# Layer normalisation and low-rank products of token groups 1 to 3 moved into the first three pipeline steps, and some semaphore waits of the steps left out

## The chip, the core and the metric

The kernel runs on one NeuronCore of a Trainium2 chip. All engines work on the same core: TensorE (PE), VectorE (DVE), ScalarE (ACT), GpSimd (POOL), and SyncE (SP), which issues the transfers. The metric is the time on the device of one execution, in microseconds (us), as the median of several runs; smaller is better. All data are fp32.

## What is computed

One transformer layer on x of shape (8, 256, 256): attention with a gated recurrence, then a feed-forward part with 4-bit weights, each behind a layer normalisation and with a residual. The part that the change concerns:

```python
def short_conv(x, w):                     # 4 taps over time, then silu
    ...
def _L0_attn_ref(hidden_states, ...):     # h = layernorm(x); H = 16 heads of 128
    q = short_conv(h @ Wq, cq)
    k = short_conv(h @ Wk, ck)
    v = short_conv(h @ Wv, cv)
    w = l2norm(rs(short_conv(h @ Ww, cv), M))
    g = jax.nn.log_sigmoid(h @ Wf1 @ Wf2)
    beta = jax.nn.sigmoid(h @ Wb)
    o = gsa2_scan(q, k, v, w, g, beta)    # two states per head, 256 tokens, softmax between
    gate = rs(h @ Wg1 @ Wg2 + bg2, DV)
    o = o * rsqrt(mean(o * o, -1) + EPS) * norm_w * jax.nn.sigmoid(gate)
    return o.reshape(...) @ Wo
x = x + _L0_attn_ref(_layernorm(x), ...)
x = x + _L0_ffn_ref(_layernorm(x), ...)
```

## The kernel before

The 2048 tokens are four groups of 512 (two sequences of 256). A group with a head is a tile: 16 x 4 = 64 tiles. The recurrence of a tile is computed by doubling in eight levels.

**Prologue.** For each of the four groups, one unrolled and three in a loop, DVE forms statistics and scales (L129 to L144), POOL takes the power -1/2 (L151), PE transposes into two banks (L160), ACT copies to normT (L177, L178), PE multiplies by Wf1 and Wg1 (L898) and ACT copies the results to f1T and g1T (L716 to L724). Then PE forms beta for all groups and heads in 64 products (L905), and ACT takes one sigmoid over them (L730). POOL builds masks after its four powers (L439 to L467). PE waits for beta's sigmoid (L908) before its first step.

**Steps.** `run` (L362 and on) gives every engine the same sequence: four unrolled steps for head 0, a loop over heads 1 to 15 with four steps in its body, and three steps at the end. A step works on four tiles at different stages: a (newest: projections, taps, own products), b (levels of the scores), c (mixing with the softmax weights), d (output projection). Within a step each engine has its own written order, and only semaphores order the engines. On PE (L913 and on): transposes of the scores of c (L989), V projection of b, Wf2 product, W projection of a (L923), K projection, gate product; then for each level k = 0 to 7 score (L960), turn (L945), mix (L979), with the Q projection behind k = 1, the transposes of w behind k = 2, of v behind k = 3, and the own products (L1067) behind k = 6. On DVE (L551 and on): V taps of b (L566), W taps of a, then per level the product (`score`, L577 and L582), the addition (L591), `mix` (L603), with the K and Q taps between them, then the scores. On ACT (L733 and on): `tap` (L761) and `silu` (L774), `keep_half` (L751), `turned` (L782), and the pieces between them. On POOL (L469 and on): `grow` (L483, L486), `cut` (L494), `eP` (L503), `rho` (L532, L537).

**Counts.** In unrolled steps a wait compares a semaphore with a constant; in the loop with a register that is computed from the head's number. The counts of a tile are 7 on some semaphores (keep_done, decay_done, source_done, add_done) and 8 on others.

Of the kernel before, what the change touches and what calls it, by code (L numbers as in the profile page):

```python
# [31 lines left out]
P = 128  # L32
# [53 lines left out]
def layer_kernel(nc, x, Wq, Wk, Wv, Ww, cq, ck, cv, Wf1, Wf2, Wb, Wg1, Wg2, bg2, norm_w, Wo,  # L86
                 gate_W, gate_s, up_W, up_s, down_W, down_s, out):
    ctx = ExitStack()
    with ctx:
# [24 lines left out]
        class Norm:  # L114
# [10 lines left out]
            def vector_group(self, dve, g, first=None, rest=None):  # L125
                if first is not None:
                    dve.wait_ge(first if isinstance(g, int) else rest, 16)
# [3 lines left out]
                for c in range(NC):  # L131
# [5 lines left out]
                                  ).then_inc(self.var_ready, 1)  # L137
                dve.wait_ge(self.rstd_ready, g + 1)
# [7 lines left out]
            def vector(self, dve, first=None, rest=None):  # L146
                first_then_loop(dve, lambda g: self.vector_group(dve, g, first, rest))
# [15 lines left out]
            def tensor(self, pe, banks, then=None):  # L163
                def group(g):
                    at_least(pe, self.norm_done, g * KT)
                    for k in range(KT):
                        self.turn(pe, banks[k], g, k)
                    if then is not None:
                        then(g)
# [14 lines left out]
            def scalar(self, act, banks, then=None, mirrored=False):  # L184
                def group(g):
                    for k in range(KT):
                        self.copy_group(act, banks[k], g, k, mirrored)
                    if then is not None:
                        then(g)
# [8 lines left out]
def attention(nc, sem, norm, args):  # L198
# [5 lines left out]
    with ctx:  # L204
# [23 lines left out]
        normw = sb("normw", [P, 1])  # L228

# [61 lines left out]
        beta_full = sem("beta_full")  # L291
# [29 lines left out]
        def moved(i, k):  # L321

            return walk(scan[:, i.u, :], 0, (2 ** (k + 1), TT // 2 ** (k + 1)), (TT + 2 ** k, 2), (1, 2 ** k))

# [35 lines left out]

        def run(engine_step):
# [11 lines left out]
        with nc.Block() as block:  # L373

            @block.sync
            def _(sp):
                sp.dma_start(resid[:, 0:NC, :], x_v[:, 0:NC, :]).then_inc(x_first, 16)
                sp.dma_start(resid[:, NC:, :], x_v[:, NC:, :]).then_inc(x_rest, 16)
                sp.dma_start(conv[:, 0, 0:HID].rearrange("p (k c) -> p k c", k=KT),
                             Wf1.rearrange("(k p) c -> p k c", p=P)).then_inc(const_in, 16)  # L380
                sp.dma_start(conv[:, 1, 0:HID].rearrange("p (k c) -> p k c", k=KT),
                             Wg1.rearrange("(k p) c -> p k c", p=P)).then_inc(const_in, 16)
                sp.dma_start(conv[:, 2, 0:KT * H].rearrange("p (k c) -> p k c", k=KT),
# [45 lines left out]
            def _(pool):  # L429
# [7 lines left out]
                norm.pool(pool)  # L437
# [4 lines left out]
                same = halves[:, 0, :, 0:P]  # L442
# [26 lines left out]
                def step(pool, a, b, c, d):  # L469
                    def grow(i, k):  # L470
# [5 lines left out]
                        at_least(pool, keep_done, i.times(7, k + 1))  # L476
                        if k == 0:
                            at_least(pool, tok_full, i.times(1, 1))
                        else:
                            at_least(pool, decay_done, i.times(7, k))  # L480
                            at_least(pool, source_done, i.times(7, k))
# [3 lines left out]
                                           ).then_inc(decay_done, 1)  # L485
# [905 lines left out]
```

## Time and profile before

| | us |
|---|---|
| median of 3 runs | 2529.15 (2529.08 to 2532.68) |
| the profiled execution | 2530.07 |
| its span in the profile | 2528.4 |
| start of step 0 on PE | 45.73 |
| PE, DVE, ACT, POOL busy | 2161.5, 1852.5, 1654.5, 1444.5 |

The profile is of one execution. Its page gives for each engine the busy time and its share of the span; the timeline lists instructions in order of time, with what ended the idle time ahead of each; the windows view gives, for a stretch of time, the busy time of an engine and the clock that PE was granted, as a share of full speed; the DMA view lists the queues, q14 and q8 those that fetch instructions. The span lies 1.67 us inside the execution's time. The loop of attention steps runs from some 157 us to some 2060 us, the feed-forward part after it.

### The profile page before, as it was taken

To read this page: it belongs to the slowest core of one execution; us is meant where nothing else is said; L and a number is where in the kernel's file an instruction comes from. 1 tells how busy PE (TensorE), PEld (TensorE's weight loads), DVE (VectorE), ACT (ScalarE), POOL (GpSimd) and SP (SyncE) were. 2 spreads that over 40 slices of the span, in tenths; PEclk is the share of its full clock that TensorE was granted. 3 is DMA by queue.
4 is the path that set the end of the run, shared out by engine and by line. 5 is a ranking of instruction groups with operands and counts; after the bars stand their busy time and mean duration, and the time that the engine had idled before them with its cause. 6 is when DMAs were issued, how large, how long until landed. Compare 5 with 4: busy or idle time off the path is not lost. (4 is left out here: it accounts for less than half of the span.)

```text
span 2528.4 us, 48369 instructions
## 1 busy us (share of the span) xinstructions
PE 2161.5 (85%) x11776; PEld 1594.1 (63%) x11776; DVE 1852.5 (73%) x4684; ACT 1654.5 (65%) x3946; POOL 1444.5 (57%) x1780
## 2 busy tenths in 40 slices
PE   6788888888888888888888888888888884889999
PEld 4566666666666666666666666666666663555555
DVE  3688888888888888888888888888888885641121
ACT  3777777777777777777777777777777762321111
POOL 2667676666666667676767676767666662110000
PEclk9899999999999999999999999999999996899999
DMA  1000000000000000000000000000000002000000
GB/s 51 1 11 5 11 4 10 4 10 4 10 4 10 4 11 4 11 4 11 4 11 4 11 4 11 4 11 4 11 4 11 4 1 53 1 9 1 8 9 9
DMA packets 50610, 22.43 MB, mean 9 GB/s; under 512 B 18656, under 2 KB 50144, under 8 KB 50400
## 3 DMA queue, kind: packets, MB, share of 16 engines
q1 hardware_dynamic: 50400, 20.55, 3.1%
q14 instruction: 191, 1.56, 0.2%
q8 instruction: 19, 0.31, 0.1%
HBM read 18.44 MB, written 2.10 MB: 8 GB/s over the span
## 5 line engine op out<-in xcount | busy, mean ns | idle before, releaser
L566 DVE SCALAR_TENSOR_TENSOR conv<-pj,taps,conv 128x510 f32<-128x510 f32 (+2 forms) x768 | 577.5, 752 | 79.5 <-ACT conv L761 65.1
L483 POOL TENSOR_TENSOR scan<-halves,scan 128x256 f32<-128x256 f32 x448 | 332.6, 742 | 407.2 <-ACT halves L751 407.2
L960 PE MATMUL xb<-a_lev,lT 128*128 128x128 f32 x1792 | 301.5, 291 | 169.3 <-issue 122.3
L960 PEld LDWEIGHTS xb<-a_lev,lT 128*128 128x128 f32 x1792 | 240.6, 191 | 293.6 <-ACT lT L782 146.9
L928 PE MATMUL pj<-normT,w_in 128*128 128x512 f32 x768 | 372.0, 607 | 41.2 <-DVE conv L566 39.3
L494 POOL TENSOR_TENSOR a_lev<-a_own,masks 128x768 f32<-128x768 f32 (+1 forms) x128 | 264.5, 2086 | 229.5 <-DVE a_own L708 229.5
L503 POOL TENSOR_TENSOR eP<-eT,halves 128x256 f32<-128x256 f32 x448 | 348.2, 783 | 0.2 <-ACT eT L791 0.2
L979 PE MATMUL xb<-eP,halves 128*128 128x128 f32 x1792 | 294.2, 287 | 45.4 <-POOL eP L503 27.3
L486 POOL TENSOR_TENSOR scan<-halves 128x256 f32<-128x256 f32 x448 | 310.3, 693 | 0.0
L751 ACT ACTIVATE halves<-scan 128x512 f32<-128x512 f32 x448 | 298.5, 666 | 1.0 <-POOL scan L486 1.0
L603 DVE COPY_PREDICATED mix_own<-masks,xb 128x256 f32<-128x256 uint32 x448 | 271.1, 605 | 24.1 <-PE xb L979 21.4
L979 PEld LDWEIGHTS xb<-eP,halves 128*128 128x128 f32 x1792 | 237.0, 192 | 79.9 <-DVE mix_own L603 54.2
L761 ACT ACTIVATE conv<-pj,taps 128x512 f32<-128x512 f32 x256 | 173.3, 683 | 161.3 <-PE pj L928 95.5
L582 DVE TENSOR_TENSOR part<-xb,halves 128x256 f32<-128x256 f32 x384 | 160.4, 418 | 92.0 <-PE xb L960 74.4
L928 PEld LDWEIGHTS pj<-normT,w_in 128*128 128x128 f32 x768 | 132.0, 192 | 150.6 <-issue 100.1
L1250 DVE TENSOR_TENSOR inter<-gelu,ffn 128x512 f32<-128x512 f32 x64 | 43.9, 687 | 247.0 <-PE ffn L1333 210.1
L591 DVE TENSOR_TENSOR sT<-sT,part 128x256 f32<-128x256 f32 x448 | 217.6, 486 | 6.6
L782 ACT ACTIVATE lT<-lb 128x256 f32<-128x256 f32 x512 | 193.3, 377 | 40.3 <-PE lb L945 26.8
L1295 ACT ACTIVATE gelu<-ffn 128x512 f32<-128x512 f32 x64 | 38.1, 595 | 237.8 <-PE ffn L1323 237.8
L945 PE MATMUL lb<-ident,halves 128*128 128x128 f32 x896 | 172.2, 274 | 1.5 <-DVE ms L620 1.0
L737 ACT ACT_TABLE_LOAD x128 | 164.2, 1283 | 2.3
L852 ACT ACTIVATE a_own<-sbk,rho 128x128 f32<-128x128 f32 x256 | 73.0, 368 | 107.8 <-PE sbk L1067 107.8
(147 smaller groups left out, 4551.4 us busy)
## 6 DMA issues: line engine op xcount, KB each, us to landing
w_in<-in_L_attn_Ww SPq DMA_DIRECT2D x16, 128.0 KB, 2.2
w_in<-in_L_attn_Wk SPq DMA_DIRECT2D x16, 128.0 KB, 2.2
w_in<-in_L_attn_Wq SPq DMA_DIRECT2D x16, 128.0 KB, 2.2
w_in<-in_L_attn_Wv SPq DMA_DIRECT2D x16, 128.0 KB, 2.2
wo_raw<-in_L_attn_Wo SPq DMA_DIRECT2D x16, 128.0 KB, 2.0
out<-resid SPq DMA_DIRECT2D x4, 512.0 KB, 3.1
resid<-in_L_attn_hidden_states SPq DMA_DIRECT2D x1, 1536.0 KB, 8.2
wf<-in_L_attn_Wf SPq DMA_DIRECT2D x16, 64.0 KB, 1.9
```

Source lines behind the costliest of these rows:

```text
L483: pool.tensor_tensor(walk(line, 0, (2 * h, P // h), (TT + h, 2), (1, h)), packed(half(i, k)[:, 0:SEQ], k), walk(line, h, (2 * h, P // h), ...
L486: pool.tensor_tensor(walk(line, SEQ, (2 * h, P // h), (TT + h, 2), (1, h)), packed(half(i, k)[:, SEQ:TT], k), walk(half(i, k), 2 * h - 1, ...
L494: pool.tensor_tensor(walk(a_lev[:, low], 0, (NS * P, n), (1, NS * P)), walk(a_own[:, 2], 0, (0, n), (1, NS * P)), walk(masks[:, low, 0], 0 ...
L503: pool.tensor_tensor(packed(eP[:, k, :], k), picked(eT[:, :], k), right(c, k), ALU.mult).then_inc(ep_done, 1)
L566: dve.scalar_tensor_tensor(dst, src, taps[:, n, KW - 1 - back:KW - back], dst, ALU.mult, ALU.add).then_inc(conv_done, 1)
L591: dve.tensor_tensor(picked(sT[:, :], k), picked(sT[:, :], k), packed(part[:, k % 2, :], k), ALU.add).then_inc(add_done, 1)
L603: dve.copy_predicated(picked(mix_own[:, :, :].rearrange("p c q -> p (c q)"), k), mask_all(k).bitcast(U32), packed(xb[1][:, 0:SEQ], k)).the ...
L751: act.activation(packed(half(i, k), k), moved(i, k), ACT.Copy).then_inc(keep_done, 1)
L782: act.activation(lT[:, k % 3].rearrange("p c m -> p (c m)"), lb[:, 0:NS * P], ACT.Copy).then_inc(lev_read, 1)
L928: last = pe.matmul(pj[n % 2][:, :], w_in[:, n, k, :], normT[:, k, cols(a.u, TT)], start=(k == 0), stop=(k == KT - 1))
L960: last = pe.matmul(xb[0][:, cols(n)], lT[:, k % 3, n, :], a_lev[:, k, n, :], start=True, stop=True)
L979: last = pe.matmul(xb[1][:, cols(n)], left(c, k, n if k < 7 else 1 - n), eP[:, k, cols(n)], start=True, stop=True)
```

## The change

Group 0 alone is normalised ahead of step 0. In steps 0, 1 and 2 (a.u = 0, 1, 2 of head 0) group a.u + 1 is prepared: DVE takes the statistics at the start of the step and scales behind the last W tap; POOL takes the power ahead of cut; PE transposes, and multiplies by Wf1, Wg1 and Wb, behind levels 1 to 6, all in the bank ob, which the newest tiles do not yet use; ACT copies between its own pieces. Beta's sigmoid is taken per group in steps 0 to 3, in place, behind the sigmoid of f, and POOL waits for it ahead of rho. Wf1, Wg1 and Wb get tiles of their own (low_w, beta_w) instead of the tile conv. The masks are built in the second half of `halves`; the waits for them stand in step 0 (DVE) and step 1 (ACT). Second, in the steps waits are left out that another wait covers: keep_done and decay_done in DVE's score; mix_full and ep_done in ACT's keep_half from level 3; x_full in turned; lev_read in PE's turn and for d; cut_done in PE's score but for levels 0 and 3; et_read in the loop; f_read, gate_read, tok_read, vt_read and og_done at single places. The counts of 7 become 8 (the last increment of a tile is 2), so that waits can share a register. The diff, cut to its core (the same change of `times(7, ...)` to `times(LV, ...)` at other places is left out):

```diff
-            def vector_group(self, dve, g, first=None, rest=None):
+            def vector_stats(self, dve, g, first=None, rest=None):
...
+            def vector_scale(self, dve, g):
                 dve.wait_ge(self.rstd_ready, g + 1)
                 at_least(dve, self.turned, g * KT)
...
+        def norm_ahead(a):
+
+            return a is not None and isinstance(a.g, int) and a.u < NP - 1
...
-                norm.pool(pool)
+                norm.pool_group(pool, 0)
 
...
-                        at_least(pool, keep_done, i.times(7, k + 1))
+                        at_least(pool, keep_done, i.times(LV, k + 1))
...
-                                           ).then_inc(decay_done, 1)
+                                           ).then_inc(decay_done, 2 if k == 6 else 1)
...
+                    if norm_ahead(a):
+                        norm.pool_group(pool, a.u + 1)
...
+                        if isinstance(a.g, int):
+                            pool.wait_ge(beta_ready, a.u + 1)
...
-                norm.vector(dve, x_first, x_rest)
-                dve.wait_ge(masks_ready, 9)
+                norm.vector_stats(dve, 0, x_first, x_rest)
+                norm.vector_scale(dve, 0)
...
-                        if k < 7:
-                            at_least(dve, keep_done, b.times(7, k + 1))
-                        else:
-                            at_least(dve, decay_done, b.times(7, 7))
...
+                    if norm_ahead(a):
+                        norm.vector_stats(dve, a.u + 1, x_first, x_rest)
...
+                        if k == 0 and norm_ahead(a):
+                            norm.vector_scale(dve, a.u + 1)
...
+                        if isinstance(a.g, int) and a.u == 0:
+                            dve.wait_ge(masks_ready, 9)
...
+                def low_copy(g, n, bank):
+
+                    act.wait_ge(low_full, 3 * g + n + 1)
+                    if n == 0:
+                        act.activation(f1T[:, cols(g, TT)], bank[:, :], ACT.Copy).then_inc(low_read, 1)
+                    elif n == 1:
+                        act.activation(g1T[:, cols(2 * g, SEQ)], backwards(bank[:, 0:SEQ], SEQ), ACT.Copy)
+                        act.activation(g1T[:, cols(2 * g + 1, SEQ)], bank[:, SEQ:TT], ACT.Copy).then_inc(low_read, 1)
+                    else:
+                        act.activation(beta[:, :, cols(g, NC)], bank[:, 0:NC * H].rearrange("p (c h) -> p h c", h=H),
+                                       ACT.Copy).then_inc(low_read, 1)
+
+                norm.copy_group(act, pj[0], 0, 0, True)
+                norm.copy_group(act, pj[1], 0, 1, True)
+                low_copy(0, 0, xb[0])
+                low_copy(0, 1, xb[1])
+                low_copy(0, 2, lb)
...
-                        at_least(act, mix_full, i.times(LV, k + 1 - 2 * LV))
-                        at_least(act, ep_done, i.times(LV, k + 1 - 2 * LV))
...
+                        if k < 3 or c is None:
+                            at_least(act, mix_full, i.times(LV, k + 1 - 2 * LV))
+                            at_least(act, ep_done, i.times(LV, k + 1 - 2 * LV))
...
-                        at_least(act, x_full, b.times(LV, max(k - 2, 0)))
...
+                    def group_ahead(k):
+
+                        if not norm_ahead(a):
+                            return
+                        if k < KT:
+                            norm.copy_group(act, ob, a.u + 1, k, True)
+                        else:
+                            low_copy(a.u + 1, k - KT, ob)
+
+                    if norm_ahead(a) and a.u == 1:
+                        act.wait_ge(masks_ready, 9)
...
+                        if isinstance(a.g, int):
+                            act.wait_ge(low_read, 3 * a.u + 3)
+                            act.activation(beta[:, :, cols(a.u, NC)], beta[:, :, cols(a.u, NC)], ACT.Sigmoid
+                                           ).then_inc(beta_ready, 1)
...
                     turned(2)
+                    group_ahead(0)
                     silu(a, W)
                     keep_half(b, 5)
                     tap(a, Q)
                     turned(3)
+                    group_ahead(1)
                     keep_half(b, 6)
...
                     turned(4)
+                    group_ahead(2)
...
                     turned(5)
+                    group_ahead(3)
...
                     turned(6)
+                    group_ahead(4)
                     silu(a, Q)
...
+                def low_product(g, n, bank):
+
+                    if n < 2:
                         for k in range(KT):
-                            last = pe.matmul(xb[n][:, :], conv[:, n, k * P:(k + 1) * P], normT[:, k, bass.ds(g * TT, TT)],
+                            last = pe.matmul(bank[:, :], low_w[:, n, k, :], normT[:, k, cols(g, TT)],
                                              start=(k == 0), stop=(k == KT - 1))
-                        last.then_inc(low_full, 1)
-
-                norm.tensor(pe, [pj[0], pj[1]], low_products)
-                for ch in range(NCH):
-                    for k in range(KT):
-                        last = pe.matmul(lb[:, ch * H:(ch + 1) * H], normT[:, k, ch * P:(ch + 1) * P],
-                                         conv[:, 2, k * H:(k + 1) * H], start=(k == 0), stop=(k == KT - 1))
-                last.then_inc(beta_full, 1)
-                pe.wait_ge(low_read, 2 * NP + 1)
-
-                def cols(c, n=P):
-                    return slice(c * n, (c + 1) * n)
+                    else:
+                        for ch in range(NC):
+                            for k in range(KT):
+                                last = pe.matmul(bank[:, cols(ch, H)], normT[:, k, cols(g * NC + ch)], beta_w[:, k, :],
+                                                 start=(k == 0), stop=(k == KT - 1))
+                    last.then_inc(low_full, 1)
+
+                norm.turn(pe, pj[0], 0, 0)
+                norm.turn(pe, pj[1], 0, 1)
+                pe.wait_ge(const_in, 64)
+                pe.wait_ge(norm.norm_done, KT)
+                low_product(0, 0, xb[0])
+                low_product(0, 1, xb[1])
+                low_product(0, 2, lb)
+                pe.wait_ge(low_read, 1)
 
...
-                        at_least(pe, lev_read, b.times(8, k))
+                            at_least(pe, keep_done, b.times(LV, k + 1))
+                        else:
+                            at_least(pe, source_done, b.times(LV, LV))
...
-                            at_least(pe, cut_done, b.times(2, 1 if k < 3 else 2))
+                            if k in (0, 3):
+                                at_least(pe, cut_done, b.times(2, 1 if k < 3 else 2))
...
-                        at_least(pe, et_read, c.times(1))
+                        if isinstance(c.g, int):
+                            at_least(pe, et_read, c.times(1))
...
-                        at_least(pe, lev_read, 8 * d.upto(2))
...
+                    def group_ahead(k):
+
+                        if k < 1:
+                            return
+                        if k == 1:
+                            norm.turn(pe, ob, a.u + 1, 0)
+                            return
+                        pe.wait_ge(norm.norm_done, (a.u + 1) * KT + min(k - 1, KT))
+                        if k == 2:
+                            norm.turn(pe, ob, a.u + 1, 1)
+                            return
+                        pe.wait_ge(low_read, 3 * (a.u + 1) + k - 3)
+                        if k < 6:
+                            low_product(a.u + 1, k - 3, ob)
+
                     for k in range(LV):
                         score(k)
                         turn(k + 1)
                         mix(k)
+                        if norm_ahead(a) and k < 7:
+                            group_ahead(k)
...
                         if k == 1:
                             project(a, Q)
...
                         if k == 2 and a is not None:
 
-                            at_least(pe, f_read, a.times(1, 1))
+                            if c is None:
+                                at_least(pe, f_read, a.times(1, 1))
...
                         if k == 3 and b is not None:
 
-                            at_least(pe, gate_read, b.times(1))
+                            if a is None:
+                                at_least(pe, gate_read, b.times(1))
...
                             at_least(pe, vt_read, a.times(1))
-                            at_least(pe, tok_read, a.times(1, 1))
+                            if b is None:
+                                at_least(pe, tok_read, a.times(1, 1))
...
                         at_least(pe, mix_read, c.times(LV, LV - 1))
-                        at_least(pe, vt_read, c.times(1, 1))
-                        at_least(pe, og_done, c.times(1))
```

## Rows read from the trace of the kernel before

**Rows 1.** The page, busy time, share of span and instructions of each engine.

```profile
PE 2161.5 (85%) x11776; PEld 1594.1 (63%) x11776; DVE 1852.5 (73%) x4684; ACT 1654.5 (65%) x3946; POOL 1444.5 (57%) x1780
```

**Rows 2.** Timeline, prologue: start, length (us), engine, line, operation [idle before].

```profile
11.97 6.20 PE L898 MATMUL xb<-normT,conv 128*128 128x512 f32 x8 [0.84 <-ACT normT L178]
...
20.21 3.69 PE L898 MATMUL xb<-normT,conv 128*128 x8 [1.17 <-ACT normT L178]
...
23.36 0.29 POOL L440 TENSOR_SCALAR_AFFINE_SELECT anti<-anti 128x128 f32<-128x128 f32 x1
...
30.58 4.13 POOL L465 TENSOR_TENSOR masks<-halves 128x256 f32<-128x256 f32 x6
...
35.36 8.56 PE L905 MATMUL lb<-conv,normT 128*128 128x16 f32 x64
...
44.00 1.28 ACT L730 ACT_TABLE_LOAD   x1 [7.70 <-issue]
...
45.73 2.07 PE L1004 MATMUL fb<-f1T,wf 128*128 128x512 f32 x2 [1.81 <-ACT beta L730]
```

**Rows 3.** Timeline, PE, line 989: start of step 3, of the first loop step, three later.

```profile
126.19 0.66 PE L989 MATMUL sbk<-ident,sT 128*128 128x128 f32 x4 [0.49 <-DVE sT L591]
157.36 0.65 PE L989 MATMUL sbk<-ident,sT 128*128 128x128 f32 x4 [0.66 <-DVE sT L591]
...
1044.35 0.65 PE L989 MATMUL sbk<-ident,sT 128*128 128x128 f32 x4 [0.66 <-DVE sT L591]
1077.29 0.65 PE L989 MATMUL sbk<-ident,sT 128*128 128x128 f32 x4 [0.49 <-DVE sT L591]
1108.54 0.66 PE L989 MATMUL sbk<-ident,sT 128*128 128x128 f32 x4 [0.48 <-DVE sT L591]
```

**Rows 4.** Timeline at a loop branch; then the DMA view of 1000 to 1127 us.

```profile
1050.08 1.27 ACT L761 ACTIVATE conv<-pj,taps 128x512 f32<-128x512 f32 x2 [1.31 <-issue]
1051.85 1.53 DVE L566 SCALAR_TENSOR_TENSOR conv<-pj,taps,conv 128x510 f32<-128x510 f32 x2 [2.61 <-ACT conv L761]
...
q14 instruction: 12, 0.10, 0.3%
```

**Rows 5.** Windows, PE: stretch, its length, busy (count), granted clock, DMA share, GB/s.

```profile
44.00:48.00 4.00, 2.27 (x3) 0.50 0.00 0
```

**Rows 6.** Timeline, PE, W projection (line 923) of step 0 and of step 2.

```profile
47.60 3.62 PE L923 MATMUL pj<-normT,w_in 128*128 128x256 f32 x8
...
97.35 1.89 PE L923 MATMUL pj<-normT,w_in 128*128 128x256 f32 x8
```

**Rows 7.** Timeline, prologue, the pieces of one group on each engine.

```profile
19.08 1.38 DVE L141 TENSOR_SCALAR normed<-resid,moments,rstd 128x256 f32 x4 [3.02 <-PE pj L160]
20.38 1.40 DVE L129 BATCH_NORM_STATS2 stats<-resid 128x6 f32 x4
22.39 1.01 POOL L151 TENSOR_TENSOR rstd<-var_eps,minus_half 128x4 f32<-128x4 f32 x1 [5.24 <-DVE var_eps L136]
23.74 1.04 PE L160 MATMUL pj<-ident,normed 128*128 128x128 f32 x8
28.11 0.60 ACT L720 ACTIVATE f1T<-xb 128x512 f32 x1 [2.33 <-PE xb L898]
```

**Rows 8.** Timeline, step 0, PE: the own products (line 1067).

```profile
62.27 2.08 PE L1067 MATMUL sbk<-qT,kT 128*128 128x128 f32 x8 [5.28 <-ACT qT L774]
```

**Rows 9.** Timeline, step 1: DVE's V taps, PE's own products.

```profile
69.40 2.31 DVE L566 SCALAR_TENSOR_TENSOR conv<-pj,taps,conv 128x510 f32<-128x510 f32 x3 [2.25 <-ACT conv L761]
88.96 1.92 PE L1067 MATMUL sbk<-qT,kT 128*128 128x128 f32 x8
```

**Rows 10.** Timeline, step 2: the same two.

```profile
99.31 2.31 DVE L566 SCALAR_TENSOR_TENSOR conv<-pj,taps,conv 128x510 f32<-128x510 f32 x3 [0.86 <-ACT conv L761]
122.86 1.06 PE L1067 MATMUL sbk<-qT,kT 128*128 128x128 f32 x8
```

**Rows 11.** Timeline, a loop step, DVE: score(2).

```profile
1000.52 0.42 DVE L582 TENSOR_TENSOR part<-xb,halves 128x256 f32<-128x256 f32 x1 [1.13 <-PE xb L960]
```

More of the change, by code:

```diff
@@ L144, in vector_group, with vector @@
                                       ).then_inc(self.normed_ready, 1)
[L146 to L147 removed]
+            def vector_group(self, dve, g):
+                self.vector_stats(dve, g)
+                self.vector_scale(dve, g)
+            def vector(self, dve):
+                first_then_loop(dve, lambda g: self.vector_group(dve, g))
             def pool_group(self, pool, g):
@@ L161, in turn, with tensor @@
                 last.then_inc(self.turned, 1)
-            def tensor(self, pe, banks, then=None):
+            def tensor(self, pe, banks):
                 def group(g):
@@ L182, in copy_group, with scalar @@
                                    ).then_inc(self.norm_done, 1)
-            def scalar(self, act, banks, then=None, mirrored=False):
+            def scalar(self, act, banks):
                 def group(g):
                     for k in range(KT):
-                        self.copy_group(act, banks[k], g, k, mirrored)
-                    if then is not None:
-                        then(g)
+                        self.copy_group(act, banks[k], g, k)
                 first_then_loop(act, group)
@@ L746, in keep_half @@
                         else:
-                            at_least(act, decay_done, i.times(7, k))
-                            at_least(act, source_done, i.times(7, k))
-                        at_least(act, mix_full, i.times(LV, k + 1 - 2 * LV))
-                        at_least(act, ep_done, i.times(LV, k + 1 - 2 * LV))
-                        act.activation(packed(half(i, k), k), moved(i, k), ACT.Copy).then_inc(keep_done, 1)
+                            at_least(act, decay_done, i.times(LV, k))
+                            at_least(act, source_done, i.times(LV, k))
+                        if k < 3 or c is None:
+                            at_least(act, mix_full, i.times(LV, k + 1 - 2 * LV))
+                            at_least(act, ep_done, i.times(LV, k + 1 - 2 * LV))
+                        act.activation(packed(half(i, k), k), moved(i, k), ACT.Copy).then_inc(keep_done, 2 if k == 6 else 1)
                     def tap(a, n):
```

58 lines of the change are left out of this document (19 added, 39 removed).

## Prediction

> **What bounds the kernel now.** I read the page first. PE is busy 85% of the span, DVE 73%, ACT 65%, POOL 57% [rows 1]; no engine is full, so a share alone prices nothing here and each stage has to be read by itself. The timeline of the start shows the prologue. PE's two low-rank products of group 0 end at 18.17 (11.97 + 6.20), those of the other groups take 3.69 us each, the 64 beta products run from 35.36 to 43.92, then a table load and one sigmoid pass on ACT, and only at 45.73 does step 0 begin [rows 2]. Up to there the attention pipeline does nothing. From there on a step is a ring through DVE taps, PE projections, ACT copies, POOL products and DVE scores: the transposes of L989 mark its length, 31.17 us in the fourth unrolled step (126.19 to 157.36) and 31.25 us in the middle of the loop (1077.29 to 1108.54) [rows 3]. The step that holds the loop's branch is longer, 32.94 us (1044.35 to 1077.29) [rows 3]: there ACT and DVE stand still 1.31 and 2.61 us while instructions are fetched, 12 packets, 0.10 MB, in one pass [rows 4]. So there are three places where the change can act: the prologue once, steps 0 to 2 once, and 60 loop steps.
>
> **Part 1, the prologue.** After the change PE does only group 0 ahead of step 0: the products that end at 18.17 and then 16 of the 64 beta products, 16/64 x 8.56 = 2.1 us. The wait left (one copy of f1T) is by then done. The table load and the sigmoid over all groups leave the path. Step 0 starts at about 20.3 instead of 45.73: **-25.4**. Bounds: 18.2 if the beta products lie wholly beside other waits, 22.5 if they take twice as long at the lower clock. POOL built the masks from 23.36 to 34.71 in the old order [rows 2], 11.3 us; now they start behind the first power, at some 8 us, and end near 20, well ahead of the first masked copy in step 0, so their moved wait costs nothing; had they to be waited for, that would show on DVE at the end of step 0.
>
> **The clock.** Between 44 and 48 us the granted clock is 0.50 [rows 5], that is 1.2 GHz of 2.4; before that PE ran the 16-column beta products and then stood waiting for ACT. The W projection of step 0 takes 3.62 us there, that of step 2 1.89 [rows 6], and the Wf2 product ahead of it 2.07 [rows 2], at full clock by the same ratio about 1. With only 16 beta products and no wait I take step 0's first products at full clock: 5.5 us from 45.73 to 51.22 (47.60 + 3.62) become 2.8, **-2.7** (bounds 0 and -2.7). Later, PE's idle stretches in steps 0 to 2 are filled with group work; low-clock stretches there should shrink: **-1.5** (0 to -2.6).
>
> **Steps 0 to 2, what the three groups cost there.** The pieces of one group, from the old prologue [rows 7]: DVE statistics 1.40 with two short operations behind, 2.0 in all until POOL's power starts (20.38 to 22.39), scaling 1.38; POOL power 1.01; PE transposes 1.04, then two low products 3.69 [rows 2] and 2.1 of beta; on ACT f1T's copy of 512 columns 0.60, and by it an estimate of 0.6 for each of the two copies of normT and for g1T's, 0.4 for beta's. None of this vanishes; what counts is what it pushes. PE, ACT and DVE are in order, and all group products use the one bank ob, so each goes PE, ACT, PE before the next.
> Step 0 has no b and c, so little to hide behind. From the end of the W projection to the first own product (62.27) lie 11.05 us [rows 6, 8]. Put in series there: DVE scaling 1.38 between the W and K taps, one bank of transposes 0.52 ahead of the Q projection, a copy 0.6 ahead of silu W, the table load 1.28 that now falls between sigmoid and silu, and two low products of 1.85 each, behind which score and own products wait on PE: **+7.5**; the beta products lie beside ACT's w_sq and silu.
> Step 1: the statistics (2.0) fit into the 2.25 us that DVE is idle ahead of the V taps [rows 9]; scaling 1.38, a transpose 0.52, one low product 1.85 and the f1T copy 0.6 ahead of w_sq remain: **+4.4** on the own products at 88.96 [rows 9].
> Step 2: DVE has only 0.86 us idle ahead of its V taps [rows 10], so 1.1 of the statistics shows, and POOL's power stands ahead of cut, 0.5 of it uncovered; with 4.4 as in step 1 that is **+6.0** on the own products of 122.86 [rows 10].
> Bounds of the three: if only DVE's 2.0 + 1.38 counts, 3.4 each, 10; if every PE (6.8), ACT (2.8) and scaling (1.4) piece is in series, 11 each, 33. I take 17.9, nearer to the lower end, because in the old timeline none of the engines is full in these steps.
> The per-tile beta sigmoid (64 columns a tile, beside ACT's f sigmoid, whose table it shares) delays ACT by an estimated 0.1 to 0.2 in each of four steps: **+0.5**. POOL's new wait for it stands ahead of rho; queued behind it are grow and cut, but the sigmoid is issued some 10 us earlier, so nothing waits.
>
> **Part 2, the waits in the loop.** A loop step loses 16 waits on ACT (keep_half 8, turned 8), 8 on DVE (score) and 20 on PE, and the counts of a tile now share registers. What a wait with register arithmetic costs is bounded by rows 3: the unrolled step, whose waits are constants, is 31.17, the loop step 31.25, so all of that arithmetic is worth about 0.1 us a step. The idle time ahead of DVE's score(2), 1.13 us, ends with PE's product [rows 11], not with the removed keep_done. So most of the removed waits are not last on the ring; I take **-1** over 60 steps, bounds 0 and -9 (0.15 a step, as if twice the whole difference between the two kinds of step were gone). None of the removed waits ordered the ring, so there is nothing later that becomes due; if one covers less than it seems, the step would come out shorter, not longer.
>
> **The branch.** POOL, with a short body, does not stop at the branch; ACT and DVE do [rows 4]. 12 packets a pass are 6 each. In the compiled program of before the two bodies have 513 and 528 instructions; the diff takes 64 and 32 waits from them, 12% and 6%, less than one packet of six. I take it that five or six still do not stay where six do not, and the stop remains: 0. Bounds: the whole loop-back excess, 32.94 - 31.3 = 1.6 us, times 15 = 24 less, or a second fetch each time, which is a rival.
> The Trainium skill, "Runtime: NRT & Kernel Launch", section "Instruction fetch mechanics", says that a taken branch to a target outside the window held of the instructions forces a fetch before execution goes on, and that the window of engines other than PE is 512 instructions in two blocks. The trace agrees on the stop. By that rule a body that shrank below the window and lay well in it would lose the stop, which is the third rival.
>
> **Sum.** -25.4 - 2.7 - 1.5 + 7.5 + 4.4 + 6.0 + 0.5 - 1 = -12.2. The profiled execution took 2530.07 us (span 2528.4, 1.67 around it); it becomes 2517.9. It lies 0.92 above the median of the three runs, 2529.15, so the time to predict is **2517.0**.
>
> **Rivals.**
> 1. The three steps give all of it back: group work in series, 33 instead of 17.9, and no clock gained (+4.2): 2517.0 + 15.1 + 4.2 = 2536 at its far end, mostly 2524 to 2534. For it: ob is one bank with five round trips a step. Against: DVE's 2.25 and PE's 5.28 us of idle time in these steps [rows 8, 9]. Chance 0.08.
> 2. Slower: the loop's first instruction now falls on the last few of a fetched stretch on DVE, so each branch waits for two fetches one after the other. Place: the branch, 15 times; price 2.61 each [rows 4], +39; 2517.0 + 39 = 2556. It decides from 12.2 / 15 = 0.8 us a branch on. For it: the prologue in front of the loop changes in length, and the four unrolled steps too. Against: it needs a hit on few places of many. Chance 0.05.
> 3. The branch stop vanishes, since the bodies are shorter: -24, 2493. Against: the bodies shrink by 12% and 6% only. Chance 0.06.
> 4. The change does more in the loop than it seems to: 0.15 us a step, -9, 2508. Chance 0.05, inside the range. That the removed waits do nothing at all is within the forecast (2518).
>
> **How the numbers follow.** Forecast 0.76, rivals 0.08, 0.05, 0.06, 0.05. Low end: the steps at their lower bound (-7.9), the clock's bound (-1.1) and a third of the waits' bound (-3): 2505. High end: the steps at 25 instead of 17.9: 2524. The range 2505 to 2524 leaves out rivals 1 to 3, about 0.2. A difference under 0.2% (5.1 us) cannot be told from no change here. Faster (below 2524.1): 0.76 + 0.05 + 0.06 = 0.87; same, rival 1: 0.08; slower: 0.05.
>
> **What would show it.** In the profile after: step 0's first Wf2 product at 20.3 us (part 1), its duration 1.0 rather than 2.1 (clock), the own products of step 0 at about 41.7 (62.27 - 25.4 - 2.7 + 7.5), those of steps 1 and 2 some 26.7 + 4.4 and 33.9 + 6.0 us behind each other, L989 in the loop 31.2 apart and 32.9 at the branch (waits, fetch). Wrong it is if steps 0 to 2 together take over 30 us more than before, or if L989's distance in the loop moves by over 0.15 us either way: that times 60 is more than any term left uncertain.

## The result: a gain of 0.23%, half of what was forecast

| | before | after |
|---|---|---|
| median | 2530.68 us (20 runs, 2527.03 to 2534.97) | 2525.24 us (20 runs, 2518.86 to 2530.08) |
| ratio after to before | | 0.9977, 95% interval 0.9971 to 0.9984 |
| profiled execution | 2530.07 us, span 2528.4 | 2530.08 us, span 2528.4 |

The kernel gained 5.4 us between the medians, 5.8 us by the ratio (0.0023 x 2530.68; 4.0 to 7.3 by the interval). Forecast were 12.2 us, 2517.0, with a range of 2505 to 2524; 2525.24 lies outside it. Of the 8.2 us between 2517.0 and 2525.24, 1.5 are the starting point: the forecast was taken from the median of three runs of the kernel before, 2529.15, and twenty runs have 2530.68. The profiled execution of the changed kernel happens to be the longest of its twenty (its mean granted clock, 0.978, is their lowest; the shortest, 2518.86 us, had 0.985), so the two spans are equal and only stages can be compared, not ends.

The page of the changed kernel, busy time and instruction queues, against [rows 1]: nearly the same work, DVE 13 us less busy.

```profile
PE 2159.9 (85%) x11776; PEld 1593.3 (63%) x11776; DVE 1839.7 (73%) x4684; ACT 1654.3 (65%) x3953; POOL 1448.8 (57%) x1780
...
q14 instruction: 190, 1.56, 0.2%
q8 instruction: 19, 0.31, 0.1%
```

The timeline of its first 25 us (start, length, engine, line, operation, idle time before), against [rows 2]:

```profile
7.59 2.91 DVE L143 TENSOR_SCALAR normed<-resid,moments,rstd 128x256 f32<-128x256 f32 x4 [1.14 <-POOL rstd L157]
13.43 6.04 PE L933 MATMUL xb<-normT,low_w 128*128 128x512 f32 x8 [0.84 <-ACT normT L182]
14.67 4.13 POOL L476 TENSOR_TENSOR masks<-halves 128x256 f32<-128x256 f32 x6
19.30 1.85 PE L938 MATMUL lb<-beta_w,normT 128*128 128x16 f32 x16
21.01 1.10 PE L1043 MATMUL fb<-f1T,wf 128*128 128x512 f32 x2
24.65 1.28 ACT L827 ACT_TABLE_LOAD   x1
```

Step 0 begins at 21.01 instead of 45.73, with its first product at full clock (1.10 against 2.07). The masks end at 18.80 beside this. The scaling of group 0 takes 2.91 instead of 1.38 us; the rest of the prologue has about the lengths that were forecast.

The own products of steps 0, 1 and 2 (PE), against [rows 8 to 10]:

```profile
42.43 2.05 PE L1124 MATMUL sbk<-qT,kT 128*128 128x128 f32 x8 [0.92 <-ACT qT L793]
74.34 1.13 PE L1124 MATMUL sbk<-qT,kT 128*128 128x128 f32 x8 [0.17 <-ACT qT L793]
113.20 1.12 PE L1124 MATMUL sbk<-qT,kT 128*128 128x128 f32 x8
```

They come at 42.43, then 31.91 and 38.86 us behind each other, where 26.7 and 33.9 were the old distances: +5.2 and +5.0.

The step marks of PE, line 1028 (line 989 of [rows 3]): step 3, the first loop step, then one pass of the loop with its branch in the first of the four steps.

```profile
116.62 0.66 PE L1028 MATMUL sbk<-ident,sT 128*128 128x128 f32 x4 [0.52 <-DVE sT L602]
150.40 0.65 PE L1028 MATMUL sbk<-ident,sT 128*128 128x128 f32 x4 [1.17 <-DVE sT L602]
...
1038.98 0.65 PE L1028 MATMUL sbk<-ident,sT 128*128 128x128 f32 x4 [0.59 <-DVE sT L602]
1071.97 0.66 PE L1028 MATMUL sbk<-ident,sT 128*128 128x128 f32 x4 [0.52 <-DVE sT L602]
1103.31 0.65 PE L1028 MATMUL sbk<-ident,sT 128*128 128x128 f32 x4 [0.62 <-DVE sT L602]
1134.60 0.66 PE L1028 MATMUL sbk<-ident,sT 128*128 128x128 f32 x4 [0.51 <-DVE sT L602]
1166.04 0.65 PE L1028 MATMUL sbk<-ident,sT 128*128 128x128 f32 x4 [0.59 <-DVE sT L602]
```

The loop begins 7.0 us earlier (150.40 against 157.36), not 11.2. Step 3 took 33.78 us here, against 31.17; part of it ran at low clock, as the windows of PE show (stretch, length, busy (count), granted clock, DMA share, GB/s):

```profile
140.00:144.00 4.00, 2.36 (x16) 1.00 0.06 14
144.00:148.00 4.00, 3.94 (x21) 0.57 0.00 0
148.00:152.00 4.00, 2.83 (x24) 1.00 0.00 2
```

And the loop got longer: in this pass its second step takes 31.34 us (1071.97 to 1103.31), the third 31.29, where 31.23 and 31.22 are the old means over fifteen passes. Over 60 steps that is 1904.8 against 1901.5 us. So two questions went to the chip: is it the waits that lengthen the loop, and what would the prologue's part give alone?

### The profile page after: what moved, and what is told of

Its sections match the earlier page's. It is cut to its first block and busy times, and to the rows that moved or that the text cites. A ratio compares the mean times of both kernels' runs of the same rounds, so it can differ in the third digit from the quotient of the medians.

```text
span 2528.4 us, 45486 instructions
## 1 busy us (share of the span) xinstructions
PE 2159.9 (85%) x11776; PEld 1593.3 (63%) x11776; DVE 1839.7 (73%) x4684; ACT 1654.3 (65%) x3953; POOL 1448.8 (57%) x1780
## 5 line engine op out<-in xcount | busy, mean ns | idle before, releaser
L494 POOL TENSOR_TENSOR scan<-halves,scan 128x256 f32<-128x256 f32 x448 | 324.8, 725 | 410.0 <-ACT halves L770 410.0
L602 DVE TENSOR_TENSOR sT<-sT,part 128x256 f32<-128x256 f32 x448 | 203.8, 455 | 8.7
```

Source lines behind the costliest of these rows:

```text
L494: pool.tensor_tensor(walk(line, 0, (2 * h, P // h), (TT + h, 2), (1, h)), packed(half(i, k)[:, 0:SEQ], k), walk(line, h, (2 * h, P // h), ...
L602: dve.tensor_tensor(picked(sT[:, :], k), picked(sT[:, :], k), packed(part[:, k % 2, :], k), ALU.add).then_inc(add_done, 2 if k == 7 else 1)
```

## The experiments

All times of the loop below come from the same view as above, the step marks of PE, in one profile of each kernel; in kernels whose PE body stays, steps 2 to 4 agree to 0.2 us over all passes, step 1, which holds the branch, to 0.4 behind the first pass. "Moved" says whether part 1 is in. The columns 1 to 4 are the steps of a pass, as means of fifteen passes. Code is fetched in packets on the instruction queues; below, a stretch is the code of such a fetch.

| kernel | moved | loop begins | 1 | 2 | 3 | 4 | 60 steps | time or ratio |
|---|---|---|---|---|---|---|---|---|
| before | no | 157.36 | 32.85 | 31.23 | 31.22 | 31.46 | 1901.5 | 1 |
| after | yes | 150.40 | 32.92 | 31.33 | 31.30 | 31.44 | 1904.8 | 0.9977 |
| 1 part 1 alone | yes | 148.03 | 35.73 | 31.23 | 31.22 | 33.78 | 1979.5 | 1.0234 (1.0210 to 1.0257) |
| 2 part 2 alone | no | 159.75 | 32.88 | 31.23 | 31.30 | 31.45 | 1902.9 | 1.0010 (1.0001 to 1.0019) |
| 3 after, counts of 7 | yes | 146.33 | 32.93 | 31.37 | 31.23 | 31.36 | 1903.4 | 0.9968 (0.9957 to 0.9979) |
| 4 waits left out only | no | 156.13 | 32.95 | 31.24 | 31.24 | 31.37 | 1902.0 | 2533.22, one run |
| 5 part 1, PE moved by 30 | yes | 146.29 | 32.88 | 31.22 | 31.21 | 31.49 | 1902.0 | 0.9963 (0.9950 to 0.9975) |
| 6 before, PE moved by 62 | no | 160.89 | 34.78 | 31.23 | 31.22 | 33.41 | 1959.6 | 2590.28, one run |
| 7 after, ACT moved by 23 | yes | 150.38 | 32.88 | 31.33 | 31.30 | 31.44 | 1904.1 | 2524.41, one run |
| 8 before, ACT moved by 105 | no | 157.07 | 32.86 | 31.23 | 31.22 | 31.45 | 1901.6 | 2528.57, one run |
| 9 as 3, DVE moved by 27 | yes | 147.68 | 32.89 | 31.24 | 31.23 | 31.36 | 1900.8 | 0.9964 (0.9952 to 0.9977) |
| 10 after, DVE moved by 27 | yes | 146.33 | 32.87 | 31.23 | 31.31 | 31.44 | 1902.7 | 2525.28, one run |
| 11 counts of 8 only | no | 159.91 | 32.92 | 31.26 | 31.68 | 31.54 | 1910.8 | 2540.17, one run |
| 12 part 1, PE's waits out | yes | 146.14 | 32.99 | 31.23 | 31.22 | 31.41 | 1902.8 | 0.9964 (0.9951 to 0.9977) |

**1. Part 1 alone.** The changed kernel with every wait and the counts of 7 restored, for instance:

```diff
                     def score(k):
                         at_least(dve, x_full, b.times(LV, k + 1))
+                        if k < 7:
+                            at_least(dve, keep_done, b.times(7, k + 1))
+                        else:
+                            at_least(dve, decay_done, b.times(7, 7))
...
+                        at_least(pe, lev_read, b.times(8, k))
                         for n in range(NS):
                             last = pe.transpose(lb[:, cols(n)], left(b, k, n), ident[:, :])
```

> Part 1 alone: the normalisation and low-rank products of groups 1 to 3 in the first three steps, all waits of the loop and the counts of 7 as before. Theory (the loop gives back what the prologue gains): the first loop step begins (PE's transposes of the scores) at 150 us as in the changed kernel, against 157.4 before; the 60 loop steps take 1901.5 us as before, not 1904.8; total about 9 us under before. Rival (the missing gain was lost in steps 0 to 3 alone, the loop's length follows code placement): 60 steps at 1904.8 here too, total 5 to 6 under before.

Neither the theory nor its rival came out: this kernel is 60.7 us slower by the medians (2592.05 against 2531.39). The page's instruction queues and one pass of the step marks of this kernel:

```profile
q8 instruction: 137, 2.24, 0.4%
...
1065.69 0.43 PE L1031 MATMUL sbk<-ident,sT 128*128 128x128 f32 x2 [3.44 <-issue]
1068.45 0.58 PE L1031 MATMUL sbk<-ident,sT 128*128 128x128 f32 x2 [2.34 <-issue]
1101.96 0.66 PE L1031 MATMUL sbk<-ident,sT 128*128 128x128 f32 x4 [0.49 <-DVE sT L606]
1133.21 0.66 PE L1031 MATMUL sbk<-ident,sT 128*128 128x128 f32 x4 [0.49 <-DVE sT L606]
1164.44 0.66 PE L1031 MATMUL sbk<-ident,sT 128*128 128x128 f32 x4 [0.49 <-DVE sT L606]
```

The second and third steps are 31.25 and 31.23, as before. The loss sits at the branch alone: PE, which waits for DVE there in the kernels before and after, waits 3.44 us for nothing that the profile shows and then 2.34 us more, and q8, PE's instruction queue, carries 137 packets instead of 19. PE's loop body is fetched anew in nearly every pass. This is of the kind of the prediction's second rival, fetches at the branch that depend on where the loop starts, but on PE instead of DVE, and in a kernel that was not the one forecast.

**2. Part 2 alone**: the kernel before with the waits left out and the counts of 8.

```diff
                         at_least(dve, x_full, b.times(LV, k + 1))
-                        if k < 7:
-                            at_least(dve, keep_done, b.times(7, k + 1))
-                        else:
-                            at_least(dve, decay_done, b.times(7, 7))
...
-                        at_least(act, x_full, b.times(LV, max(k - 2, 0)))
...
-                        at_least(pe, lev_read, b.times(8, k))
...
-                                           ).then_inc(decay_done, 1)
+                                           ).then_inc(decay_done, 2 if k == 6 else 1)
```

> Part 2 alone: waits left out and counts of 8, prologue as before. Theory: the first loop step begins at 157.4 us as before, the 60 steps take 1904.8, that is 0.06 us a step more than before; total 2 to 4 us over before. Rival (waits are worth what the prediction took, -1 or better): 60 steps at 1900.5 or less, total 1 us or more under before.

Slower by 0.1% (1.0001 to 1.0019), its loop 1.4 us longer, less than half of the 3.3 us that the theory had. Part 2 by itself speeds up nothing.

**3 and 4. Counts of 7 again**, in the changed kernel and, with the old prologue, in the kernel before.

```diff
-                                           ).then_inc(decay_done, 2 if k == 6 else 1)
+                                           ).then_inc(decay_done, 1)
...
-                            at_least(dve, add_done, b.times(LV, k - 1))
+                            at_least(dve, add_done, b.times(LV - 1, k - 1))
                         dve.tensor_tensor(picked(sT[:, :], k), picked(sT[:, :], k), packed(part[:, k % 2, :], k), ALU.add
-                                          ).then_inc(add_done, 2 if k == 7 else 1)
+                                          ).then_inc(add_done, 1)
```

> The changed kernel with counts of 7 again (every increment is 1), its waits left out as in the change. Theory A (the last increment of 2 takes the instruction's own wait away, so that both waits of the last addition stand in one semaphore instruction ahead of it): the gap between the last product and the last addition of a step falls from 0.89 to 0.86 us and the 60 steps take at most 1902. Theory B (fewer waits shift DVE's additions against POOL's products on the same port): the 60 steps stay at 1904 to 1905.

> The kernel before with the waits left out, counts of 7, prologue as before. Theory A: 60 steps at most 1902 us, as in the run before this one. Theory B: 1904 to 1905. In both the first loop step begins at 157 us.

Neither theory as it stood: the loop of 3 is 1903.4, between the two, that of 4 1902.0. By position the answer is clearer. With counts of 7 the third and fourth steps are 31.23 and 31.36, with counts of 8 31.30 and 31.44. But the second step is 31.37 in 3 and 31.24 in 4, though the loop's program is the same and only what lies ahead of it differs.

**5 and 6. PE's loop body at another place.** Increments of a semaphore that nobody waits for, at the head of PE's program, where PE is idle until some 9 us: 30 of them in part 1 alone, 62 in the kernel before.

```diff
             @block.tensor
             def _(pe):
+                for _n in range(30):
+                    pe.sem_inc(pad_pe, 1)
                 pe.wait_ge(const_ready, 1)
```

> Part 1 alone as in the first run, with 30 instructions more on PE (increments of a semaphore that nobody waits for) in its idle start, which move its loop body to another place in the instruction stream. Theory (PE's loop body of 1559 instructions lies in that first run across one stretch of fetched code too many, so that it is fetched anew in every pass): the q8 packets fall from 137 to about 20, the loop's 60 steps from 1979.5 to 1901 to 1903 us, the time to 8 to 10 us under before. Rival (part 1 itself makes the loop's steps longer, by the group's tiles or the bank ob): 1979 again, about 60 us over before.

> The kernel before with 62 such instructions on PE in its idle start, so that its loop body starts at the same instruction number as in the run of part 1 alone, and nothing else. Theory (place in the instruction stream): q8 packets 137, 60 steps at about 1979 us, some 75 us over before. Rival (part 1 itself): 19 packets, 1901.5 us, as before.

The queue on the page of kernel 5, and its step marks in the loop:

```profile
q8 instruction: 20, 0.33, 0.0%
...
1033.21 0.65 PE L1034 MATMUL sbk<-ident,sT 128*128 128x128 f32 x4 [0.66 <-DVE sT L607]
1066.09 0.66 PE L1034 MATMUL sbk<-ident,sT 128*128 128x128 f32 x4 [0.48 <-DVE sT L607]
```

and the queue on the page of kernel 6, with its mark at a branch:

```profile
q8 instruction: 110, 1.80, 0.3%
...
1073.15 0.65 PE L992 MATMUL sbk<-ident,sT 128*128 128x128 f32 x4 [3.60 <-issue]
```

Both went the way of the theory, kernel 6 by less than it said (110 packets for 137, 1959.6 us for 1979). The kernel before, with nothing but 62 instructions more, loses 60 us (2590.28 in one run against a median of 2530.38), 58 of them in the loop; part 1 alone, with 30 of them, is back at 1902.0 us in the loop and at 0.9963. In the compiled programs PE's body has 1559 instructions in the kernel before and in kernels 1, 5 and 6; it stays when it starts at number 1162 (before) or 1254 (kernel 5), and is fetched anew in most passes when it starts at 1224 (kernels 1 and 6). The changed kernel's body has 1482 instructions, that of 3, 9 and 12 1510, all from number 1197 on: they stay. Four branches of kernel 6 and one of kernel 1 were passed without the stop all the same; why is open. The start was not wholly idle in kernel 6: PE's first transposes came at 10.48 us instead of 9.19, and step 0 at 50.16 instead of 45.73.

**7 and 8. ACT's place.** The same at the head of ACT's program, 23 (after) and 105 (before) increments.

```diff
             @block.scalar
             def _(act):
+                for _n in range(23):
+                    act.sem_inc(pad_act, 1)
```

> The changed kernel with 23 such instructions on ACT in its idle start, so that ACT's loop body starts at the same instruction number as in the kernel before. Theory (what the loop got longer by comes in part from where ACT's body lies when it is fetched anew at the branch): ACT's second tap behind the branch starts at 6.3 us of the step instead of 8.1, the 60 steps take 1903 us or less instead of 1904.8. Rival (counts and waits alone set it): 1904.8.

> The kernel before with 105 such instructions on ACT in its idle start: ACT's body then lies in the fetched stretches as in the changed kernel. Theory (place of ACT's body): ACT's second tap behind the branch starts some 1.8 us later, the 60 steps take 1902.5 to 1903.5 us instead of 1901.5. Rival: 1901.5 as before.

The theory fell: 1904.1 against 1904.8, 1901.6 against 1901.5, and steps 2 to 4 keep their lengths. In kernel 7 the move did change the fetches, as q14 carries 176 packets instead of 190, and the time stayed. At these places ACT's body makes no difference.

**9 and 10. DVE's place.** In the trace the changed kernel's DVE goes over to a newly fetched stretch at the end of the loop's second step; 27 increments at the head of DVE's program move that.

```diff
             @block.vector
             def _(dve):
+                for _n in range(27):
+                    dve.sem_inc(pad_dve, 1)
                 norm.vector_stats(dve, 0, x_first, x_rest)
```

> The changed kernel with counts of 7 and 27 idle instructions more on DVE ahead of its first wait, so that DVE's loop body lies in the fetched stretches as in the runs with the old prologue and the waits left out. Theory (in the changed kernel DVE goes over to the next fetched stretch just between the last product and the last two additions of the loop's second step, which costs 0.1 us there): the second step falls from 31.37 to 31.24 us, the 60 steps from 1903.4 to 1901.5 to 1902 us, the time to 8 to 10 us under before. Rival (part 1 lengthens that step by itself): 31.37 and 1903.4 stay.

> The changed kernel with the same 27 idle instructions on DVE, counts of 8. Theory: second step from 31.33 to 31.23 us, third step stays at 31.30 (that is the counts' doing), 60 steps 1903 to 1903.5 instead of 1904.8. Rival: nothing moves.

DVE's timeline at the end of the second step of the changed kernel, and the instruction queue in the DMA view of 1102.4 to 1103.4 us:

```profile
1101.83 0.42 DVE L593 TENSOR_TENSOR part<-xb,scan 128x256 f32<-128x256 f32 x1 [1.19 <-PE xb L1003]
1102.27 0.98 DVE L602 TENSOR_TENSOR sT<-sT,part 128x256 f32<-128x256 f32 x2
...
q14 instruction: 1, 0.01, 3.2%
```

The same place in kernel 10:

```profile
1096.33 0.42 DVE L596 TENSOR_TENSOR part<-xb,scan 128x256 f32<-128x256 f32 x1 [1.19 <-PE xb L1006]
1096.67 0.97 DVE L605 TENSOR_TENSOR sT<-sT,part 128x256 f32<-128x256 f32 x2
```

From the last product to the first of the two additions pass 0.44 us in the changed kernel (1101.83 to 1102.27) and 0.34 in kernel 10, where no packet comes in at that place. The second step falls to 31.23 and 31.24, as the theory said; the third stays at 31.31 with counts of 8 (kernel 10).

**11. Counts of 8 only**, in the kernel before, on all four engines as in the change.

```diff
-                                           ).then_inc(source_done, 1)
+                                           ).then_inc(source_done, 2 if k == 6 else 1)
...
-                            at_least(dve, add_done, b.times(LV - 1, k - 1))
+                            at_least(dve, add_done, b.times(LV, k - 1))
```

> The kernel before with counts of 8 alone (last increment 2), no wait left out. Theory (an increment of 2 costs the instruction its own wait): the gap from the last product to the last addition rises from 0.86 to 0.89 us, the third step from 31.22 to about 31.30, 60 steps about 1 to 2 us over 1901.5. Rival: 1901.5.

The loop is 9.3 us longer, far more than expected: the third step alone has 31.68. DVE's timeline in the kernel before, at the start of that step, and in kernel 11:

```profile
1111.11 0.17 DVE L685 TENSOR_SCALAR neg_top<-top 128x4 f32<-128x4 f32 x1
1111.22 0.69 DVE L691 TENSOR_TENSOR og<-ob,gate 128x512 f32<-128x512 f32 x1
```

```profile
1117.68 0.17 DVE L685 TENSOR_SCALAR neg_top<-top 128x4 f32<-128x4 f32 x1
1118.15 0.69 DVE L691 TENSOR_TENSOR og<-ob,gate 128x512 f32<-128x512 f32 x1 [0.30 <-issue]
...
q14 instruction: 1, 0.01, 2.7%
```

The DMA view of 1117.4 to 1118.4 us shows a packet of instructions there as well: this program's DVE body has another length, its stretch ends between neg_top and og, og starts 0.47 us behind neg_top instead of 0.11, and the step is that much longer. So this run doesn't price the counts alone; 9 against 10, with DVE's body at the same start, does, in one profile of each: 1900.8 against 1902.7.

**12. Part 1 with PE's waits left out only**; ACT's and DVE's waits and the counts of 7 stay. Against part 1 alone:

```diff
-                        at_least(pe, lev_read, b.times(8, k))
...
-                            at_least(pe, cut_done, b.times(2, 1 if k < 3 else 2))
+                            if k in (0, 3):
+                                at_least(pe, cut_done, b.times(2, 1 if k < 3 else 2))
...
-                        at_least(pe, lev_read, 8 * d.upto(2))
```

> Part 1 with only PE's waits left out; ACT's and DVE's waits and the counts of 7 as before. Theory (what part 2 does for the kernel is to keep PE's loop body in the fetched stretches that stay, and nothing else): q8 packets about 20, 60 steps 1901.5 to 1903 us, 7 to 10 us under before. Rival (ACT's and DVE's waits matter too): 60 steps over 1904 us.

As the theory had it: 0.9964, loop 1902.8, PE's body in place. Some 2 us of that loop are its first step alone, 33.63 us long where the other kernels with PE's body in place have 31.35 to 31.57; the own products in it take 1.92 us instead of 1.06, as at low clock. Kernels 5, 9 and 12 have lower medians than the changed kernel (2521.95, 2523.23 and 2520.10 against 2525.24) and beat the kernel before by 0.36 to 0.37%; their intervals (0.9950 to 0.9977) overlap that of the changed kernel (0.9971 to 0.9984), so that they beat the changed kernel too is likely and not shown.

## Why the prediction was right where it was, and what failed

**Start of step 0: right.** 21.01 for 20.3; the 0.7 is less than the 1.5 us that the scaling of group 0 lost on DVE. What held DVE there was not tested; POOL builds the masks in that time.

**Steps 0 to 2: the group work right in its sum, the later clock not.** The own products were forecast at 41.7, then 26.7 + 4.4 and 33.9 + 6.0 apart; they came at 42.43, then + 5.2 and + 5.0. At the own products of step 2 the forecast (112.7) and the trace (113.20) differ by 0.5 us. Wf2 took 1.10, as forecast. The shares of the single pieces in these distances were not tested. The term of -1.5 for later stretches at low clock is not in these distances, and nothing shows it: from 52 to 120 us of the old trace eight windows of 4 us are below full clock, from 24 to 120 us of the new one ten. From the own products of step 2 to the loop the changed kernel took 37.20 us instead of 34.50.

**Start of the loop: right on the mean of the runs, not in the changed kernel's own profile.** Forecast were 11.2 us. The six kernels with the old prologue begin the loop at 158.5 on average (156.13 to 160.89), the eight with part 1 in it at 147.7 (146.14 to 150.40): 10.8 us. Without kernel 6, whose step 0 came late, it is 10.3. The changed kernel begins at 150.40, 7.0 us earlier than the one before, and kernel 7, which differs from it in ACT's place alone, at 150.38; the other six begin by 148.03. In these two the own products of step 3 run at low clock; the changed kernel, then kernel 9, which has the same times to 0.1 us up to the own products of step 2:

```profile
145.00 1.92 PE L1124 MATMUL sbk<-qT,kT 128*128 128x128 f32 x8
...
144.28 1.06 PE L1127 MATMUL sbk<-qT,kT 128*128 128x128 f32 x8
```

Such slow own products in step 2 or 3 (1.91 or 1.92 us) stand in four of the five profiles with counts of 8 (the changed kernel, 2, 7 and 11, not 10) and in none of the nine with counts of 7, of which kernel 12 has them one step later. So the 2.7 us between 147.68 (kernel 9) and 150.40 may belong to the changed kernel and not to one execution; one profile of each doesn't decide it.

**The loop: this step failed.** Its term was -1 (0 to -9), and its sentence that the loop could come out shorter but not longer was wrong; the loop came out 3.3 us longer. The profiles, one of each kernel, take it apart: the waits left out alone are worth -0.7 in kernel 9 (1901.5 to 1900.8) and +0.5 in kernel 4 (1902.0), next to nothing, as the prediction had them; the counts of 8 cost 1.9 (9 to 10), the place of DVE's body 2.1 (10 to the changed kernel), 1.5 of it in the second step (31.23 to 31.33) and the rest in the step with the branch, which varies by itself. By way of 9 and 10 these add up to the whole: -0.7 + 1.9 + 2.1 = 3.3. The sign of being wrong that the prediction named, a step moved by over 0.15 us, was not reached (0.10). The prediction read the new counts as registers saved and did not ask what an increment of 2 does to the instruction that carries it. In the compiled loop the last addition had one wait of its own and one in the semaphore instruction ahead; with the increment of 2 both stand in that one. In kernel 11 the last addition starts 0.89 us behind the last product instead of 0.86, and in kernel 10 0.89 instead of the 0.79 of kernel 9. But it does so in all four steps, and from 9 to 10 only the third and the fourth get longer, so this gap alone doesn't explain the price. POOL's and ACT's last pieces of a tile were rearranged in the same way; which of the three makes the 0.08 us in the third and fourth steps was not tried apart.

**What the waits are there for: missed.** Part 2 was priced by the time of the waits, but it does something else: with the counts, it takes 77 of 1559 instructions from PE's loop body and 27 from the code ahead of it. Part 1 alone moves that body from 1162 to 1224 and loses 61 us; the changed kernel, with a shorter body from 1197 on, doesn't, and neither does kernel 12 with PE's waits out alone. Whether the length or the start saves it there was not tried apart. The prediction had a mechanism of this kind as its second rival, at 0.05 and for DVE, and with [rows 4] before it it never asked about PE, whose body stayed in the old loop. The rival's condition, that the start decides, holds for a body of 1559 (kernels 1, 5 and 6).
The Trainium skill, "Runtime: NRT & Kernel Launch", section "Instruction fetch mechanics", gives PE room for 2048 instructions in blocks of 16 KiB. The packets of q8 are of that size here (0.31 MB in 19), but a body of 1559 stayed or did not stay by its start alone, so a length below that number is no safety. The packets of q14 are not of 16 KiB: 0.10 MB in 12. The same section of the Trainium skill has the crossing of a block as mostly hidden. Where a packet comes in on q14 here, it cost 0.10 us between a product and the addition behind it and 0.36 ahead of og.

**The branch: right.** The stop stayed though ACT's body fell to 433 instructions, 81 fewer where the prediction took 64: the step with the branch is still 1.6 us longer (32.92 against 31.3), 12 packets a pass. The third rival, that it vanishes, did not come; nor did the first, that the three steps give all back.

**The sum with the measured terms:** -10.8 + 3.3 = -7.5, where the timed runs have 5.8 (4.0 to 7.3). With 150.4 for the start of the loop, as the changed kernel and kernel 7 both have it, the sum is -8.1 + 3.3 = -4.8, inside the interval. So the loop accounts for 4.3 us of what was missing (3.3 against -1), the start of the loop for 0.4 by the mean or 3.1 by these two profiles; which of the two holds is open. The loop's end to the end of the kernel, which no edit touches, took between 467.7 and 474.6 us in these profiles (469.5 before, 473.1 after), so single profiles can't settle it. And the range was too narrow at its upper end: it let the steps vary and took the loop's term as one that only helps.

## What to carry to other kernels

Code ahead of a loop is part of the loop's price: count each engine's loop body and where it starts, and when a part in front of it grows, look at the instruction queues before and after. If a gain doesn't appear, or a loss of several per cent comes from an edit that the loop doesn't contain, pad the engine's idle start by some instructions: that tells place from work in one run. And price an edit of the counts by the instructions that come out of it, not by the registers that it saves.

## What the runs showed that was not expected

- 62 increments of an unused semaphore, in PE's idle start, cost 60 us in a kernel of 2530 (kernel 6), nearly all of it at the loop's branch, where PE then stands idle 3.6 us in the pass shown.
- A crossing to the next fetched stretch on DVE cost 0.10 us between a product and the addition behind it (the changed kernel against 10) and 0.36 ahead of og (11); moves of ACT's body cost nothing (7 and 8).
- Waits that end early cost next to nothing: with 44 of them left out in a step, 60 steps took 0.7 us less (kernel 9) or 0.5 us more (kernel 4).
